# Second plane's conversion shared by VectorE and ScalarE by key tiles, and two score passes of the first query tile joined in one matmul

## The diff under test

`pT_lo` becomes shared from the 11th head on: VectorE converts the places of the first key tile only (4 of 13 tiles of 128x128), and ScalarE the other nine in three instructions, after its own `pT_hi`. TensorE waits for each key tile apart in `attend`, and the DMA turn of the next lo plane waits for ScalarE's part too.

The score blocks of query tiles 0 and 1 now share the third bank. For query tile 0 the passes hi*hi and hi*lo, with the same stationary tile `qT_hi`, are one matmul of 2x128 columns, which leaves two partial results in columns 0 to 127 and 384 to 511 of the bank; lo*hi is added to the first. ScalarE copies the second to SBUF, ahead of its exponentials and when GpSimd is through with the probabilities of the head before; VectorE adds it and clips.

```diff
-BANKS = [[3], [2, 0], [1]]
-BANK_COLS = [(0, 512), (512, 1024), (1024, 1280)]
+BANKS = [[3], [2], [0, 1]]
+BANK_COLS = [(0, 512), (512, 896), (896, 1280)]
-BLOCKS_DONE = [1, 3, 4]
+BLOCKS_DONE = [1, 2, 4]
+    WHOLE_THROUGH = 10
+    def shared_through(heads):
+        return max(0, min(heads, HEADS - 1) - WHOLE_THROUGH)
+    def is_shared(heads):
+        return shared_through(heads) > shared_through(heads - 1)
+    def at_keys(j):
+        return slice(4 * j, 3 * (TT - 1) + j + 1, 3)
...
                 sp.wait_ge(pT_lo_ready, g)
+                if is_shared(g):
+                    sp.wait_ge(pT_lo_rest_ready, (TT - 1) * shared_through(g))
...
             act.activation(pT[0][:, :, :], turned[0][:, :, :], ACT.Copy,
                            scale=1.0 / PROB_SCALE).then_inc(pT_hi_ready, 1)
+            if is_shared(heads):
+                act.wait_ge(turned_lo_landed, 16 * heads)
+                for j in range(1, TT):
+                    act.activation(pT[1][:, at_keys(j), :], turned[1][:, at_keys(j), :], ACT.Copy,
+                                   scale=1.0 / PROB_SCALE).then_inc(pT_lo_rest_ready, 1)
...
+            if g > 0:
+                act.wait_ge(half_lo_ready, g * TT)
+            act.wait_ge(ring_filled, USE["s", g, 2] + 1)
+            act.copy(probs[:, AREA[0]:AREA[0] + P], ring[USE["s", g, 2] % RING][:, NARROW_REST]).then_inc(narrow_copied, 1)
             for n, i in enumerate(BLOCK_ORDER):
...
-            dve.tensor_scalar(pT[1][:, :, :], turned[1][:, :, :], 1.0 / PROB_SCALE, None,
+            places = at_keys(0) if is_shared(heads) else slice(0, PLACES)
+            dve.tensor_scalar(pT[1][:, places, :], turned[1][:, places, :], 1.0 / PROB_SCALE, None,
                               ALU.mult).then_inc(pT_lo_ready, 1)
...
+                if n == 2:
+                    blk = probs[:, start:start + P]
+                    dve.wait_ge(narrow_copied, g + 1)
+                    dve.tensor_scalar(probs[:, start + P:end], bank[:, P:end - start], limit, -limit, ALU.min, ALU.max)
+                    dve.tensor_tensor(blk, bank[:, NARROW], blk, ALU.add).then_inc(ring_freed, 1)
+                    dve.wait_ge(ring_freed, USE[use] + 1)
+                    dve.tensor_scalar(blk, blk, limit, -limit, ALU.min, ALU.max).then_inc(narrow_steps, 1)
+                    wait_alone(dve, narrow_steps, g + 1)
...
+                    if i == 0:
+                        both = bank[:, :].rearrange("p (a n) -> p a n", n=P)[:, 0:4:3, :]
+                        pe.matmul(both, qT[0][:, rows], kT_both[:, :, 0:P], start=True, stop=False)
+                        mm = pe.matmul(bank[:, NARROW], qT[1][:, rows], kT[0][:, 0:P], start=False, stop=True)
+                        continue
...
             for j in range(TT):
+                if j > 0 and is_shared(g + 1):
+                    pe.wait_ge(pT_lo_rest_ready, (TT - 1) * shared_through(g) + j)
```

More of the change, by code:

```diff
@@ L48 @@
 AREA = {3: 0, 2: 512, 0: 896, 1: 1024}
-BANKS = [[3], [2, 0], [1]]
-BANK_COLS = [(0, 512), (512, 1024), (1024, 1280)]
+BANKS = [[3], [2], [0, 1]]
+BANK_COLS = [(0, 512), (512, 896), (896, 1280)]
+NARROW = slice(0, P)
+NARROW_REST = slice(384, 384 + P)
 BLOCK_ORDER = [3, 2, 0, 1]
@@ L183, in attention_phase @@
     qT = [at(f"qT_{s}", [P, S], F32R) for s in ("hi", "lo")]
-    kT = [at(f"kT_{s}", [P, S], F32R) for s in ("hi", "lo")]
+    kT_both = at("kT_hi", [P, 2, S], F32R)
+    kT = [kT_both[:, s, :] for s in range(2)]
     zT = [at(f"zT_{s}", [P, S], F32R) for s in ("hi", "lo")]
@@ L251, in attention_phase @@
     max_ready = sem("max_ready")
+    narrow_steps = sem("narrow_steps")
+    narrow_copied = sem("narrow_copied")
     exp_done = sem("exp_done")
@@ L260, in attention_phase @@
     pT_lo_ready = sem("pT_lo_ready")
+    pT_lo_rest_ready = sem("pT_lo_rest_ready")
     out_summed = sem("out_summed")
@@ L521, in slot @@
             if ahead:
-                hi(("k", g + 1), kT[0][:, :])
+                hi(("k", g + 1), kT[0])
             for n in range(1, TT):
@@ L551, in scalar_heads @@
         weight_hi([5])
-        hi(("k", 0), kT[0][:, :])
+        hi(("k", 0), kT[0])
         hi(("v", 0), v_part(0, 0))
@@ L699, in slot @@
                 dve.wait_ge(ring_filled, USE[use] + 1)
-                dve.tensor_scalar(probs[:, start:end], ring[USE[use] % RING][:, 0:end - start],
-                                  limit, -limit, ALU.min, ALU.max).then_inc(ring_freed, 1)
-                wait_alone(dve, ring_freed, USE[use] + 1)
+                bank = ring[USE[use] % RING]
+                if n == 2:
[6 more added lines that the diff above has]
+                    wait_alone(dve, narrow_steps, g + 1)
+                else:
+                    dve.tensor_scalar(probs[:, start:end], bank[:, 0:end - start],
+                                      limit, -limit, ALU.min, ALU.max).then_inc(ring_freed, 1)
+                    wait_alone(dve, ring_freed, USE[use] + 1)
                 for i in BANKS[n]:
@@ L719, in slot @@
                 lo(("q", g + 1), [t[:, :] for t in qT], slope_scale(g + 1))
-                lo(("k", g + 1), [t[:, :] for t in kT])
+                lo(("k", g + 1), kT)
             if g > 0:
@@ L752, in vector_heads @@
         weight_lo(3)
-        lo(("k", 0), [t[:, :] for t in kT])
+        lo(("k", 0), kT)
         weight_lo(4)
@@ L861, in attend @@
             for j in range(TT):
-                at_keys = slice(4 * j, 3 * (TT - 1) + j + 1, 3)
+                if j > 0 and is_shared(g + 1):
+                    pe.wait_ge(pT_lo_rest_ready, (TT - 1) * shared_through(g) + j)
                 vj = [t[:, g // 2 % 2, j, g % 2 * DH:(g % 2 + 1) * DH] for t in v]
-                for n, (l, r) in enumerate(split_passes(vj[0], vj[1], pT[0][:, at_keys, :], pT[1][:, at_keys, :])):
+                for n, (l, r) in enumerate(split_passes(vj[0], vj[1], pT[0][:, at_keys(j), :], pT[1][:, at_keys(j), :])):
                     mm = pe.matmul(bank[:, j * P:S].rearrange("p (a n) -> p a n", n=P), l, r,
```

## What the kernel has to compute

```
B, S, D, H, DH, I = 8, 512, 256, 16, 128, 1024
mod = (silu(c) @ wmod) split into sa, ca, ga, sb, cb, gb;  ga, gb = sign * max(|g|, 0.25)
h = layernorm(x) * (1 + ca) + sa
q, k, v = h @ Wq.T, h @ Wk.T, h @ Wv.T               # per head: 512 x 128
scores = clip(q @ k.T / sqrt(DH), -1024, 1024) + alibi + causal mask
attn = softmax(scores);  z = attn @ v
x = x + ga * (z @ Wo)
h = layernorm(x) * (1 + cb) + sb
u = silu(h @ w_gate) * (h @ w_up);  keep the 2 largest of every 4 in u
x = x + gb * (u @ w_down)
```

## Where the time went without the edit

| what | value |
|---|---|
| time, median of 3 runs | 1561.58 us (1559.27 to 1561.69) |
| profiled execution: its own time | 1560.33 us |
| profiled execution: span in the trace | 1558.4 us |
| PE (TensorE matmul) busy | 1526.5 us (98%) |
| PEld (TensorE weight load) busy | 1328.7 us (85%) |
| DVE (VectorE) busy | 1317.3 us (85%) |
| ACT (ScalarE) busy | 1130.2 us (73%) |
| POOL (GpSimd) busy | 962.2 us (62%) |

### One profiled run, no edit

The page is one execution under the profiler, slowest core; times in us unless marked ns, Lnnn a source line. Parts: engine busy times, 40 slices in busy tenths (PEclk is TensorE's granted clock), DMA queues, the critical chain, the costliest instruction groups (busy, mean ns, idle before and its releaser), DMA issues.

```text
span 1558.4 us, 25672 instructions
## 1 busy us (share of the span) xinstructions
PE 1526.5 (98%) x8368; PEld 1328.7 (85%) x8368; DVE 1317.3 (85%) x2820; ACT 1130.2 (73%) x2516; POOL 962.2 (62%) x1208
## 2 busy tenths in 40 slices
PE   7999999999999999999999999999999999999997
PEld 6878888888888888888888888888888877888885
DVE  6888888888888888888888888888888878788888
ACT  5777787777777877787777777777777875555553
POOL 2667666766676667666766676667566754454444
PEclk9999999999999999999999999999999999999999
DMA  8455555556554645464546554655566541111100
GB/s 288 86 87 89 85 119 89 89 89 119 96 98 88 118 88 89 89 116 88 89 89 121 90 103 82 122 89 88 99 119 128 103 126 41 42 41 51 45 15 27
DMA packets 458629, 144.81 MB, mean 93 GB/s; under 512 B 435456, under 2 KB 449792, under 8 KB 458496
## 3 DMA queue, kind: packets, MB, share of 16 engines
q1 hardware_dynamic: 458496, 143.18, 47.7%
HBM read 25.70 MB, written 8.39 MB: 22 GB/s over the span
## 4 chain that ended last, share of the span: by engine, by line
PE 49%; DVE 23%; ACT 15%; issue 7%; DMA 3%; POOL 1%; SPq 0%; DVEq 0%; ACTq 0%
PE ring L791 24%; PE ring L865 8%; PE ring L1442 7%; ACT probs L512 6%; PE out_ps L879 5%; DVE probs L700 5%; DVE pT_lo L687 4%; PE out_ps L1466 3%; ACT half_hi L476 3%; DVE kT_lo L673 3%; ACT kT_hi L458 2%; ACT zT_hi L458 2%; DVE v_lo L673 2%; DVE probs L706 1%; DMA turned_hi<-half_hi 1%
## 5 line engine op out<-in xcount | busy, mean ns | idle before, releaser
L421 POOL TENSOR_TENSOR half_lo<-probs,half_hi 128x512 f16<-128x512 f32 (+3 forms) x512 | 507.7, 1022 | 18.4 <-DMA turned_lo<-half_lo 15.7
L415 POOL TENSOR_SCALAR probs<-probs,row_inv 128x512 f32<-128x512 f32 (+3 forms) x512 | 265.0, 537 | 405.7 <-DVE row_inv L709 405.7
L512 ACT ACTIVATE probs<-probs,neg_max 128x512 f32<-128x512 f32 (+3 forms) x512 | 284.6, 556 | 271.4 <-DVE neg_max L706 270.7
L706 DVE CUSTOM_DVE_ANT_0 probs<-probs,key_rel 128x512 f32<-128x512 f32 (+3 forms) x512 | 264.8, 536 | 56.6 <-DVE probs L700 2.0
L700 DVE TENSOR_SCALAR probs<-ring 128x512 f32<-128x512 f32 (+1 forms) x384 | 227.4, 592 | 2.9 <-POOL half_lo L421 2.3
L476 ACT CAST half_hi<-probs 128x512 f16<-128x512 f32 (+3 forms) x512 | 207.8, 458 | 3.5 <-DMA turned_hi<-half_hi 2.8
L482 ACT ACTIVATE pT_hi<-turned_hi 128x1664 fp32r<-128x1664 f16 x128 | 204.4, 1597 | 0.0
L1070 POOL TENSOR_TENSOR kept_lo<-hid,kept_hi 128x512 fp32r<-128x512 f32 x62 | 103.4, 1694 | 141.8 <-ACT kept_hi L1134 141.8
L687 DVE TENSOR_SCALAR pT_lo<-turned_lo 128x1664 fp32r<-128x1664 f16 x128 | 177.3, 1385 | 1.2 <-DMA turned_lo<-half_lo 1.0
L791 PE MATMUL ring<-kT_hi,qT_hi 128*128 128x512 f32 (+3 forms) x512 | 168.7, 330 | 5.6 <-DVE kT_lo L673 5.5
L791 PE MATMUL ring<-kT_lo,qT_hi 128*128 128x512 f32 (+3 forms) x512 | 166.1, 324 | 0.0
(11 more groups left out here) (167 smaller groups left out, 4055.6 us busy)
## 6 DMA issues: line engine op xcount, KB each, us to landing
xin<-x SPq DMA_DIRECT2D x8, 512.0 KB, 4.8
attn_T<-out_T SPq DMA_DIRECT2D x7, 512.0 KB, 3.9
x<-x SPq DMA_DIRECT2D x7, 512.0 KB, 4.0
attn_in<-attn_T SPq DMA_DIRECT2D x7, 512.0 KB, 4.9
out<-y_out SPq DMA_DIRECT2D x7, 512.0 KB, 3.0
wq_raw<-wqT SPq DMA_DIRECT2D x4, 512.0 KB, 9.8
wk_raw<-wkT SPq DMA_DIRECT2D x4, 512.0 KB, 10.4
wv_raw<-wvT SPq DMA_DIRECT2D x4, 512.0 KB, 10.9
```

The source lines that it names most:

```text
L415: pool.tensor_scalar(blk, blk, row_inv[:, n:n + 1], PROB_SCALE, ALU.mult, ALU.mult).then_inc(probs_ready, 1)
L421: pool.tensor_tensor(half[1][:, cols], probs[:, AREA[i]:AREA[i] + WIDTH[i]], half[0][:, cols], ALU.subtract).then_inc(half_lo_ready, 1)
L512: act.activation(blk, blk, ACT.Exp, bias=neg_max[:, i:i + 1], scale=-1.0, accum_out=row_sum[:, n:n + 1]).then_inc(exp_done, 1)
L706: dve.tensor_tensor_reduce(blk, blk, key_rel[:, S - WIDTH[i]:S], -SLOPE[h], 3e38, ALU.add, ALU.min, neg_max[:, i:i + 1]).then_inc(max_read ...
```

## A guess before measuring

The prediction took TensorE to bound the heads: 128 slots at 0.11 us save 14 us, less 4 us allowed for TensorE's stands at take-out slots and late DMA turns, leaving 10 us: 1551 us, between 1543 and 1567 us.

## Measured

Change in run time: +0.53%.

The changed kernel takes 1568.61 us (median of 5 runs, 1568.17 to 1570.8) against 1561.58 us (5 runs): a ratio of 1.0053, with a 95% interval of 1.004 to 1.0067. It is slower by 7 us, where 10 us less was forecast.

The account below looks back on a forecast made before the run.

Parts of the forecast that it names:

- TensorE bounds the heads, so the end moves by what a slot costs TensorE: In the heads, TensorE, busy 98% of the span, sets the time as long as the other engines keep pace.
- One pass less saves 0.11 us per slot: In TensorE's score matmuls, joining two passes takes out one narrow pass, worth 0.11 us per slot.
- VectorE gains about half a microsecond per slot: On VectorE, conversion falls from 1.39 to near 0.45 us; add, second clip and wait cost an estimated 0.4 us.
- ScalarE's added work still fits in plain slots: On ScalarE, conversions of about 1.1 us and a copy of some 0.3 us fit in 2.1 us of waiting per slot.
- 128 slots: On TensorE, the pass saved was counted in 128 slots: 128 x 0.11 = 14 us.
- The rival, the loop through GpSimd growing longer than the slot: GpSimd and ScalarE's loop exceeds TensorE's slot by 0.1 us in 117 shared slots: near 1573 us; slower by over 0.2%: 0.20.

## Looking back

### Why the prediction was wrong

The main cause is VectorE's extra work to take the joined matmul's second partial result out of PSUM: an add, a second clip of 128 columns and the waits between them, 0.32 us in each slot (the work of one head). With that result left in PSUM, and its copy, add and clip gone, the changed kernel took 1542.5 us; with VectorE's steps put back and only ScalarE's copy left out, 1565.5 us; whole, 1568.6 us, where the kernel before took 1561.6.

**"TensorE bounds the heads, so the end moves by what a slot costs TensorE": half right, and the first step that failed.** It rested on a busy share of 98%. TensorE's undisturbed slot was 9.37 us, and VectorE's lap, from one reciprocal of the row sums to the next, stood only a little under it: 9.27 us before, the median of 84 laps between 400 and 1200 us. Here is one of them:

```profile
716.34 0.18 DVE L709 RECIPROCAL row_inv<-row_sum 128x3 f32<-128x3 f32 x1
...
719.40 1.36 DVE L687 TENSOR_SCALAR pT_lo<-turned_lo 128x1664 fp32r<-128x1664 f16 x1
720.68 0.68 DVE L673 TENSOR_TENSOR v_lo<-ring,v_hi 128x512 fp32r<-128x512 f32 x1
...
723.05 0.68 DVE L700 TENSOR_SCALAR probs<-ring 128x512 f32<-128x512 f32 x1
...
725.49 0.08 DVE L706 DVE_READ_ACCUMULATOR2_ANT neg_max<- 128x1 f32 x1
725.61 0.18 DVE L709 RECIPROCAL row_inv<-row_sum 128x3 f32<-128x3 f32 x1
```

With 0.1 us between two loops, a longer slot of VectorE's lost time already. With the lo plane's conversion shared and the matmuls left as they were, TensorE was busy for the same 98%, but its share of the chain that ended last rose from 49% to 85% and the time fell to 1545.8 us; of the 12.2 us won in the 116 slots behind the 12th head, 7.4 lie in the three slots around each batch change. There TensorE had stood 0.3 to 1.0 us for VectorE's lo planes in five of seven cases, and now in none; with the whole change it stood in all seven. The Trainium skill's page "Perfetto Trace Analysis", section "Identifying the Most-Contended Engine", says that matmul busy time is no good measure of how close a kernel is to its roofline. The trace agrees: 98% at 1561 us and at 1546 us. The busy share of the weight loads, 85% and 86%, told them apart no better.

**"One pass less saves 0.11 us per slot": right in mechanism.** The median slot fell from 9.37 us (conversion shared alone) to 9.27 us (joined as well, second partial result left in PSUM). But between those two kernels the time fell by 3.3 us, not 13 or 14: the first 11 slots, most of them held by VectorE's lap, took 1.0 us more, and the two at each batch change 3.0 us more in all, with TensorE standing for VectorE's lo plane of `k` at two of the seven.

**"VectorE gains about half a microsecond per slot": failed, and this turned the sign.** The conversion was forecast to fall from 1.39 to 0.45 us and took 0.83. The new steps, put at 0.4 us, took 0.32, but a further wait was put at nothing: the score blocks of the first and second tile now share the last bank, so the first tile's exponential comes later, and the reciprocal of the row sums stands some 0.18 us longer for ScalarE. In the median lap the conversion gave back 0.48 us (from its start to that of the next instruction), and the steps and the wait took 0.51. So VectorE's lap went from 9.27 to 9.31 us while TensorE's undisturbed slot came down to 9.27, and the room between them closed instead of growing. With the matmuls joined and the conversion left whole, VectorE's lap was 9.78 us. Joined alone cost 55 us, shared alone won 15 us, and both together cost 7 us: the sharing spends its gain, and more, on paying for the extraction.

**"ScalarE's added work still fits in plain slots": nearly right.** The three conversions and the copy took 1.5 us against 1.4 forecast, and ScalarE still waited 79 us for row maxima. Leaving the three conversions out of the changed kernel gave back 6.8 us, with 1561.8 us; the copy, put back alone into the kernel that leaves the second partial result in PSUM, cost 2 us with overlapping intervals. TensorE does stand where ScalarE has more to do: in each batch the slot from the fourth head to the fifth, behind the take-out, rose from 9.44 to 9.76 us on average, some 2 us in all; without the three conversions it took 9.38.

**A saving in all "128 slots" was an oversight.** In the first ten heads the conversion isn't shared, but the extraction is there: from the first head to the 12th the changed kernel lost 4.4 us. In slots 7 to 10, where VectorE's lap is as long as the slot, the price shows undiluted: 10.53 us before, 11.03 after, and 10.72 with the second partial result left in PSUM. The steps are 0.31 us of it; the other 0.19, which stay, fit the longer wait for the row sums, 0.18 us by the timeline. No run took that wait out by itself.

**The rival, the loop through GpSimd growing longer than the slot, was not the cause**, and that its time of 1573 us lay near is chance: GpSimd's wait for the reciprocals grew from 254 to 305 us, so it had more room, and the copy with its wait for GpSimd cost the 2 us above. Slower by VectorE's own lap was not among the ways named.

Why the conversion took 0.83 us shows in two laps of the changed kernel. VectorE's timeline:

```profile
715.57 0.18 DVE L755 RECIPROCAL row_inv<-row_sum 128x3 f32<-128x3 f32 x1 [0.22 <-ACT probs L547]
...
718.64 0.75 DVE L723 TENSOR_SCALAR pT_lo<-turned_lo 128x512 fp32r<-128x512 f16 x1
719.44 0.69 DVE L708 TENSOR_TENSOR v_lo<-ring,v_hi 128x512 fp32r<-128x512 f32 x1
...
721.82 0.55 DVE L746 TENSOR_SCALAR probs<-ring 128x384 f32<-128x384 f32 x1
...
722.99 0.42 DVE L740 TENSOR_SCALAR probs<-ring 128x256 f32<-128x256 f32 x1
723.33 0.28 DVE L741 TENSOR_TENSOR probs<-ring,probs 128x128 f32<-128x128 f32 x1
723.64 0.23 DVE L743 TENSOR_SCALAR probs<-probs 128x128 f32<-128x128 f32 x1
724.01 0.29 DVE L752 CUSTOM_DVE_ANT_0 probs<-probs,key_rel 128x128 f32<-128x128 f32 x1
...
724.58 0.08 DVE L752 DVE_READ_ACCUMULATOR2_ANT neg_max<- 128x1 f32 x1
724.88 0.17 DVE L755 RECIPROCAL row_inv<-row_sum 128x3 f32<-128x3 f32 x1 [0.22 <-ACT probs L547]
...
727.95 1.33 DVE L723 TENSOR_SCALAR pT_lo<-turned_lo 128x512 fp32r<-128x512 f16 x1
...
734.62 0.18 DVE L755 RECIPROCAL row_inv<-row_sum 128x3 f32<-128x3 f32 x1 [0.22 <-ACT probs L547]
```

GpSimd's timeline in the same laps, four lo blocks in each row:

```profile
717.94 3.26 POOL L446 TENSOR_TENSOR half_lo<-probs,half_hi 128x512 f16<-128x512 f32 x4
...
727.82 3.26 POOL L446 TENSOR_TENSOR half_lo<-probs,half_hi 128x512 f16<-128x512 f32 x4 [0.54 <-DMA turned_lo<-half_lo]
```

The first lap takes 9.31 us, the second 9.74 us. In the first, GpSimd had begun its first lo block 0.70 us ahead of the conversion; in the second a DMA turn came 0.54 us late, GpSimd began 0.13 us ahead, and the conversion took 1.33 us instead of 0.75. That first block takes 1.17 us, and both times the conversion ended 0.29 us after it. The shortest of the 84 conversions took 0.43 us, so the forecast of 0.45 was right for the conversion by itself; in 82 of the 84 it began beside a running GpSimd block. Scaling the 1.39 us of before by 4/13 scaled a wait along with the work: the six conversions of the kernel before that began without a running block, of 84, took 1.03 us.

The first lap also shows the new steps and the wait. From the second bank's clip to the last maximum's read it takes 2.76 us (721.82 to 724.58), against 2.44 in the lap before (723.05 to 725.49); from there to the reciprocal 0.30 against 0.12. The third bank's part, from its clip to the first tile's maximum, takes 1.02 us (722.99 to 724.01). With the second partial result left in PSUM this part took 0.70 us, by VectorE's timeline of that run:

```profile
717.91 0.56 DVE L733 TENSOR_SCALAR probs<-ring 128x384 f32<-128x384 f32 x1
718.61 0.29 DVE L739 CUSTOM_DVE_ANT_0 probs<-probs,key_rel 128x128 f32<-128x128 f32 x1
```

Not tried: the joined matmul with a cheaper way to add the two halves.

### What to carry to other kernels

Where an engine is busy for 98%, look how much of the chain of waits runs over it before a gain there is counted in full. Here it was 49%: 0.59 us taken from each conversion on an engine that seemed to have room, busy for 85%, brought 15 us, and 0.1 us taken from TensorE's slot on top of that brought 3 us. Price the whole way out of PSUM when partial results are put side by side: a matmul pass of 0.1 us saved on one engine became two small instructions of 0.3 us and a wait of 0.18 us on another. Look too at what a new order of blocks makes others wait for, and don't scale a measured duration that holds a wait. Try the parts of a change apart, as one may pay for the other.

### What the runs showed of the hardware

VectorE's conversion of f16 to the 32-bit format and GpSimd's subtraction hold each other up. In the changed kernel, between 400 and 1200 us, the same 512-column conversion took from 0.43 to 1.38 us. In 82 of 84 slots a GpSimd block was running when it began; nine in ten of these conversions ended 0.28 to 0.29 us behind that block's end, however much of the block was left. The other two took 0.43 us. The other way round, GpSimd's 384-column lo block took 1,608 ns on average in the kernel with the conversion of 1,664 columns and 1,095 ns in the one with that of 512 (four of 13 blocks). The Trainium skill's page "SBUF — State Buffer", section "SBUF: two separate sides", says that VectorE in its two-port mode and GpSimd share a pair of ports by an exclusive lock, and that the loser is blocked for the whole instruction. The trace agrees: the conversion is stretched by what is left of GpSimd's block, less some 0.14 us (0.43 less 0.29), and not by a share of it. Which mode VectorE was in, no run shows.
